# Down weights of a mixture of experts issued by ScalarE on a DMA queue of its own

## What was changed

The loads of an expert's down weights leave SP's program. ACT issues them, on its own queue: for the first four experts behind its part of the first batch, and for expert e+4 in `rows_out(e)`, right behind the wait for the down matmuls of e and ahead of the wait for the scatter and the copy of the rows. No load is issued for experts beyond the last. The transfers are the same, and so are slots, sizes and semaphores.

```diff
@@ sync (SP) @@
-            def load_dn(e, first=False):
-                s = e.slot4
-                if not first:
-                    sp.wait_ge(S["d_done"], e.n - 3)
-                sp.dma_start(dn_raw[:, s, 0:2 * C].rearrange("p (k c) -> p k c", k=2),
-                             moe_down[e.n][0:2 * P, :].rearrange("(k p) c -> p k c", p=P)).then_inc(dn_in[s], DMA)
-                sp.dma_start(dn_raw[0:I - 2 * P, s, 2 * C:3 * C], moe_down[e.n][2 * P:I, :]).then_inc(dn_in[s], DMA)
...
             for off in range(4):
                 load_gu(Expert(0, off), first=True)
-                load_dn(Expert(0, off), first=True)
...
                 for off in range(4):
                     load_gu(Expert(i, off + 2))
-                    load_dn(Expert(i, off))
...
-            for off in range(4):
-                if off < 2:
-                    load_gu(Expert(0, E - 2 + off))
-                load_dn(Expert(0, E - 4 + off))
+            for off in range(2):
+                load_gu(Expert(0, E - 2 + off))
@@ scalar (ACT) @@
+            def load_dn(e):
+                s = e.slot4
+                act.dma_start(dn_raw[:, s, 0:2 * C].rearrange("p (k c) -> p k c", k=2),
+                              moe_down[e.n][0:2 * P, :].rearrange("(k p) c -> p k c", p=P)).then_inc(dn_in[s], DMA)
+                act.dma_start(dn_raw[0:I - 2 * P, s, 2 * C:3 * C], moe_down[e.n][2 * P:I, :]).then_inc(dn_in[s], DMA)
...
             early_step(0, False)
+            for off in range(4):
+                load_dn(Expert(0, off))
             with act.Fori(1, B) as s:
                 early_step(s, True)
...
-            def rows_out(e):
+            def rows_out(e, load):
                 act.wait_ge(S["d_done"], e.n + 1)
+                if load:
+                    load_dn(e + 4)
                 if not (isinstance(e.i, int) and e.off < 2):
                     act.wait_ge(added[e.slot2], e.pair * DMA)
                 act.activation(y_e[:, e.slot2, :], row_bank[e.slot2][:, 0:HC], ACT.Copy).then_inc(S["y_ready"], 1)
```

More of the change, by code:

```diff
@@ L535, in rows_out, with step @@
                 act.activation(sidx_now[:, e.slot2:e.slot2 + 1], cut(sidx, e.n, 1), ACT.Copy).then_inc(S["scol_ready"], 1)
-            def step(e, up=True, hidden=True, xs=True, y=True):
+            def step(e, up=True, hidden=True, xs=True, y=True, load=True):
                 if up:
@@ L544, in step @@
                 if y:
-                    rows_out(e + -2)
+                    rows_out(e + -2, load)
             act.wait_ge(S["idx_ready"], 1)
@@ L553, in group @@
                 for off in range(4):
-                    step(Expert(i, base + off), hidden=not first or off >= 1, xs=not last or off < 2, y=not first or off >= 2)
+                    step(Expert(i, base + off), hidden=not first or off >= 1, xs=not last or off < 2, y=not first or off >= 2,
+                         load=not last or off < 2)
                     if off == 0:
@@ L563, in _ @@
             group(0, NU + LAST, base=4 * LAST, last=True)
-            step(Expert(0, E), up=False, xs=False)
-            step(Expert(0, E + 1), up=False, hidden=False, xs=False)
+            step(Expert(0, E), up=False, xs=False, load=False)
+            step(Expert(0, E + 1), up=False, hidden=False, xs=False, load=False)
             def f_split_hi_gu(c, n):
```

## The computation

```python
logits = x @ gate_w.T
scores = jax.nn.softmax(logits, axis=-1)
topk_w, topk_i = jax.lax.top_k(scores, K)             # K = 6
...
valid = pos < CAP                                     # CAP = 64
slot = jnp.where(valid, pos, CAP)
buf = jnp.zeros((E, CAP + 1, H), x.dtype).at[flat_i, slot].set(x[token_ids])
g = jnp.einsum('ech,ehi->eci', buf, w_gate)           # E = 64, H = 512, I = 352
u = jnp.einsum('ech,ehi->eci', buf, w_up)
y = jnp.einsum('eci,eih->ech', jax.nn.silu(g) * u, w_down)
out_slots = y[flat_i, slot] * (flat_w * valid)[:, None]
return out_slots.reshape(T, K, H).sum(axis=1)
...
shared = jax.nn.silu(hidden_states @ sw_gate) * (hidden_states @ sw_up) @ sw_down
return y + shared
...
x = x + _L0_ffn_ref(_L0_cond_ref(x, side, side, w0, u0, cond), ...)
x = x + _L1_ffn_ref(_L1_cond_ref(x, side, side, w1, u1, cond), ...)
```

## The kernel as it stood

| | us |
|---|---|
| median of 3 runs | 1363.64 |
| lowest and highest run | 1357.74, 1374.26 |
| profiled execution, its time | 1363.1 |
| profiled execution, its span | 1361.2 |
| PE, DVE, ACT, POOL busy in the span | 1142.4, 788.5, 503.8, 363.1 |

### Profiler output for the unedited kernel

One profiled execution on the slowest core, in us unless ns is written; L12 is line 12 of the kernel. 1 busy time (PEld: TensorE's weight loads), 2 busy tenths in 40 slices (PEclk: granted clock), 3 DMA queues, 4 the chain that ended last, 5 costly groups with the idle time before them and its releaser, 6 DMA issues.

```text
span 1361.2 us, 16351 instructions
## 1 busy us (share of the span) xinstructions
PE 1142.4 (84%) x5233; PEld 736.3 (54%) x5233; DVE 788.5 (58%) x1060; ACT 503.8 (37%) x884; POOL 363.1 (27%) x260
## 2 busy tenths in 40 slices
PE   0299979899967885877777739999999999999997
PEld 0243434344433443433333327887888788878886
DVE  8889898974265665566655634445434543454343
ACT  2254544531333433433233324336333633363331
POOL 4523332310264665565545630000000000000000
PEclk9999999999988888889888878999999999999999
DMA  5681201110499999999999964222522253224220
GB/s 173 233 281 40 87 31 46 58 61 23 175 352 350 352 356 355 354 354 353 353 352 353 353 211 155 93 93 85 194 93 92 93 187 105 87 85 146 94 70 31
DMA packets 73394, 250.44 MB, mean 184 GB/s; under 512 B 8048, under 2 KB 16496, under 8 KB 64432
## 3 DMA queue, kind: packets, MB, share of 16 engines
q1 hardware_dynamic: 61584, 232.16, 48.4%
q0 software_dynamic: 11776, 17.83, 5.8%
HBM read 228.47 MB, written 25.95 MB: 187 GB/s over the span
## 4 chain that ended last, share of the span: by engine, by line
PE 47%; DVE 19%; DMA 12%; SPq 9%; issue 6%; ACT 5%; DVEq 0%; POOL 0%; ACTq 0%; POOLq 0%
PE bank L1163 26%; PE bank L1176 11%; DMA xg<-x_rows,gidx_now 5%; SPq L238 4%; DVE wkv_tmp L725 3%; PE bank L1074 3%; SPq L236 2%; PE bank L1046 2%; SPq L230 2%; DVE wkv_tmp L702 2%; PE bank L1121 2%; DVE wkv_tmp L707 2%; DMA acc_even<-y_e,sidx_now 2%; DMA gu_raw<-in_moe_gu 2%; DVE wkv_tmp L706 2%
## 5 line engine op out<-in xcount | busy, mean ns | idle before, releaser
L1095 PE MATMUL bank<-gu_raw,xs 128*64 128x352 f32 x1024 | 187.9, 515 | 47.4 <-DMA gu_raw<-in_moe_gu 30.5
L1163 PE MATMUL bank<-x1f_hi,dn_hi 128*128 128x512 f32 x512 | 201.0, 393 | 5.9 <-DVE x1f_lo L952 3.2
L1163 PE MATMUL bank<-x1f_lo,dn_hi 128*128 128x512 f32 x512 | 200.2, 391 | 0.0
L1163 PE MATMUL bank<-x1f_hi,dn_lo 128*128 128x512 f32 x512 | 200.1, 391 | 0.0
L933 DVE TENSOR_TENSOR gu_raw<-gu_raw,bank 128x512 f32<-128x512 f32 x64 | 44.0, 688 | 218.9 <-ACT gu_raw L602 218.9
L1046 PE MATMUL bank<-x,sgu 128*128 128x512 f32 x352 | 157.4, 604 | 6.4 <-DVE h_sh L777 6.4
L1095 PEld LDWEIGHTS bank<-gu_raw,xs 128*64 128x64 f32 x1024 | 80.7, 153 | 138.1 <-issue 112.9
L602 ACT ACTIVATE gu_raw<-bank 128x512 f32<-128x512 f32 x64 | 38.3, 598 | 265.3 <-PE bank L1163 265.2
L1046 PEld LDWEIGHTS bank<-x,sgu 128*128 128x128 f32 x352 | 66.7, 194 | 88.1 <-issue 76.7
L1121 PE MATMUL bank<-dn_raw,hs 128*64 128x256 f32 (+1 forms) x768 | 108.0, 421 | 5.4 <-DMA dn_raw<-in_moe_down 5.2
L1163 PEld LDWEIGHTS bank<-x1f_hi,dn_hi 128*128 128x128 f32 x512 | 96.8, 189 | 28.6 <-ACT gu_raw L585 5.2
(11 more groups left out here) (121 smaller groups left out, 1718.2 us busy)
## 6 DMA issues: line engine op xcount, KB each, us to landing
gu_raw<-in_moe_gu SPq DMA_DIRECT2D x64, 1408.0 KB, 21.6
dn_raw<-in_ffn_w SPq DMA_DIRECT2D x64, 768.0 KB, 4.3
dn_raw<-in_moe_down SPq DMA_DIRECT2D x64, 512.0 KB, 16.8
dn_raw<-in_moe_down SPq DMA_DIRECT2D x64, 192.0 KB, 19.7
side_sb<-in_side_u SPq DMA_DIRECT2D x32, 256.0 KB, 6.5
x_rows<-xrow SPq DMA_DIRECT2D x4, 1152.0 KB, 5.4
x_sb<-in_x_u SPq DMA_DIRECT2D x16, 256.0 KB, 3.0
acc_even<-y_sh SPq DMA_DIRECT2D x16, 256.0 KB, 2.0
```

Source lines behind the costliest of these rows:

```text
L1095: mm = pe.matmul(moe_bank[s][side * CAP:(side + 1) * CAP, 0:I], xs[:, s4, j, :], gu_raw[:, at:at + I], start=j == 0, stop=j == NJ - 1)
L1163: mm = pe.matmul(dst[:, :], w[:, s, at:at + P], x[c % 2][:, j * T:(j + 1) * T], start=j == 0 and n == 0, stop=j == NJ - 1 and n == 2)
```

## On the chip

The edit cost 1.3% of the run time.

The changed kernel takes 1374.5 us (median of 4 runs, 1371.87 to 1377.94); the kernel before took 1360.69 us beside it. The ratio is 1.0132, 95% interval 1.009 to 1.0174: slower by about 18 us. It is larger than the quotient of the two medians because it compares fast executions only, and one of the four before, at 1374.26 us, lies over 1.5% above the fastest of them and counts as slow. The profiled executions have spans of 1376.0 and 1361.2 us, so they differ by 14.8 us, and it is this difference that the traces can place.

The account below looks back on a forecast made before the run. It took the kernel, where the change acts, to be bound by moving weights, with DMA engines full. Its terms, -3.5 + 2, were given as about -2 us, hence 1361 us, range 1344 to 1377 us.

Parts of the forecast that it names:

- the early part: First stage: SyncE, with a third of the bytes gone, fetches the next unit earlier; returns 0 to 3.9 us, say 2.
- ScalarE's queue holds down loads only: ScalarE's queue: at most four experts of 0.7 MB, so about 1 us of issues per expert was expected.
- 1.04 us for each expert, as forecast: Expert stage: two issues per expert cost ScalarE about 1 us; it is busy some 2 of 6.1 us.
- The strongest way to lose: Expert stage: ScalarE's issues blocked 4 us per expert, DMA runs dry; 0.5 us for each of 64 experts, 1395 us.
- nothing in the expert stage is on the path while DMA is full: Expert stage: ScalarE's issues and later result-row copies cost 0 us while the DMA engines are full.
- the delay of the result rows by the issues: Expert stage: the copy of result rows comes up to 1 us later, at times held by the scatter anyway; 0 us.
- down loads may fill idle engines at its start: Start of the expert stage: down loads may fill DMA engines at 0.45 share; 1 to 2 us gained.
- 2 us more of serial work: End of the expert stage: last gate and up weights may land last, an estimated 2 us of further serial work behind them.

Follow-up runs that it names:

- a second kernel: Against the kernel before: only the first four experts' down loads moved to ScalarE, behind its part of the first batch; ratio 1.0096, 1368.58 us beside 1353.23.

## Looking back

### Why the prediction was wrong

The main cause of the outcome: ScalarE issues eight down loads in a row early in the first stage, behind its part of the first batch; seven of them take 0.44 to 0.78 us, the eighth is held for 11.19 us, and all that stands behind it in ScalarE's program waits. DVE's next scan comes 14.35 us later, and the experts start 10.85 us later (368.50 instead of 357.65 us). It is shown by an edit of one instruction: with only that eighth load issued later, the kernel's ratio to the one before was 1.0051 (1.0014 to 1.0088) instead of 1.0132 (1.009 to 1.0174), and the experts started at 357.15 us. That is about 11 of the 18 us; the cause of the other 7 stays open. With only the eight early loads on ScalarE, and all later ones left to SyncE, the ratio was 1.0096 and the held issue 9.93 us.

Point by point:

- **That the early part returns 0 to 3.9 us, say 2, because SyncE fetches the next unit earlier.** This is the step that failed, and its sign was wrong: in place of a return the experts started 10.85 us later. It counted what SyncE is relieved of and put what ScalarE takes over at the same moment at nothing, without a reason for this stage. The profile before had the number: SyncE's own issue of these loads was held once for 10.25 us. The prediction read it as SyncE's loss, while ScalarE has the exponentials behind it that DVE's scan waits for. The term should have been a loss of up to 10 us, in a stage in which DVE was busy for 30.07 of 34 us. Nor did SyncE gain: in the changed kernel it fetched the next unit at 76.65 us instead of 74.55. With the eighth, the last two or all eight of the early issues given later, it fetched that unit at 62 to 65 us, 10 to 12 us earlier than before, and the experts started at 354.4 to 357.2 us; with these loads on SyncE they started at 354.18, 357.19 and 357.65 us. So an earlier fetch brought nothing that stands out of this scatter.
- **That ScalarE's queue holds down loads only, at most four experts of 0.7 MB, and so isn't held.** Wrong for eight issues in a burst beside SyncE's 5.6 MB. With seven there the longest took 0.54 us, with six 0.49 us. Spread out over the expert stage it was nearly right: 120 issues took 62.45 us, 1.04 us for each expert, as forecast; three were held, for 6.84, 5.59 and 1.80 us.
- **The strongest way to lose: ScalarE's issues are held as SyncE's are.** The mechanism was the right one; its place was wrong, and its size for the later issues too: it was put in the expert stage, at 4 us for each of 64 experts and 1395 us in all. The hold that cost time came in the first stage; in the expert stage there were three, together 14.23 us and not 256.
- **That nothing in the expert stage is on the path while DMA is full.** Right that the moved bytes buy no rate: the share of DMA from 500 to 600 us was 1.05 before and after, at 354 and 357 GB/s. The Trainium skill says so in "DMA: Bandwidth & Descriptors", section "Issuing engines are not separate DMA queues": transfers started on any engine run on the same 16 DMA engines, and using more issuing engines saves only the time to initiate them. The trace agrees, in that the rate stayed. But the term of 0 us was too small. Every kernel with the later loads on ScalarE and no long hold was slower than the one before: ratios 1.0052, 1.0068, 1.0065, 1.0051 and 1.0073, each with an interval above 1, some 7 to 10 us. It isn't the delay of the result rows by the issues: with the issues behind the copies of the rows the ratio was 1.0073. Two things go along with it in these traces. The first is that SyncE's gate and up loads no longer stand behind down loads in one queue (SyncE waits over 300 us for gate and up matmuls instead of 34.9), while the tensor engine waits 88 to 97 us for gathered tokens instead of 50.0, or 65.8 with only the first four experts' loads moved. But it no longer waits for gate and up weights, 30.5 and 30.2 us in those two traces, and the one with 65.8 and 30.2 us had the shortest expert stage of all, so these waits don't explain the time. The second is the end of the stage: in its last 40 us the DMA share was 0.65 to 0.73 in all six kernels with the later loads on ScalarE, against 0.89 before and 0.94 with only the first four experts' loads moved. The stage moves the same bytes, some 156 MB (345 GB/s over 453.24 us before, 342 over 456.85 after), so by an estimate from these shares (0.16 to 0.29 less of 40 us, at 1.05 when full) that is 6 to 11 us of full transfer, about the size of the rest of the loss. No run changed this end alone, so its part stays open.
- **The expert stage: down loads may fill idle engines at its start, 1 to 2 us less, and at its end there are 2 us more of serial work.** No row gave the 2 us, and no run measured either term alone. From the first gate and up matmuls to the first transposes of the dense stage it was 456.85 us after and 453.24 before, 3.6 us more. With only the first four experts' loads moved one execution needed 439.18 us there (365.78 to 804.96), and at the same DMA share of 1.05, from 600 to 700 us, it moved 374 GB/s, the kernel before 354 and the changed one 363. So differences of a few microseconds between single traces of this stage are no measurement; the ratios are.
- **The size.** The forecast was a change by -2 us (its terms add up to -1.5). Measured is +1.32%, or 18 us: 0.8% for the held issue, by the run that moved it alone, and 0.5% that stays when it is moved. That 1374.5 us lies inside the forecast range, 1344 to 1377 us, is owed to the width of the range and not to the mechanism.

### What to carry to other kernels

Issues of the same 192 KB size, one after another on one queue, took 0.56 us and 11.19 us here, so before issues are moved to a compute engine, look in the profile for the longest issue, not the median, and ask what stands behind it in that engine's program. Bursts of prefetches belong on an engine with nothing urgent behind them, or are to be spread out: of the 120 later issues here three were held, the longest for 6.84 us. And where the DMA engines were full, the second queue brought no bandwidth; it changed what the engines wait for.

### What the runs showed of the hardware

I had expected that room in a queue is a matter of megabytes on the way. Here ScalarE's queue took seven issues of together 2.6 MB without a hold (0.44 to 0.78 us each) while SyncE's 5.6 MB were under way, and held the eighth, of 192 KB, until 72.57 us; the first of its loads had landed at 72.15 us. In a second kernel the hold ended at 71.51 us and the first load landed at about 71.6 us. Later, with the first expert's loads landing after 4.3 and 5.3 us, eight issues in a row took 0.44 to 0.63 us each.

A fixed count of seven is not what decides. SyncE's issue at 58.02 us was held for 10.25 us with eleven loads of its queue under way, and one of ScalarE's at 607.03 us was held for 6.84 us with only six, and neither hold ended within a microsecond of a landing in its queue. Whether the limit is one of rows or of something else was not tried.
